# Edge network: keys evicted ahead of a norm, the rectifier in pieces inside a chain, and a quarter of a product on GpSimd

## What was changed

In the edge network only. ScalarE evicts the first half of the next group's keys (`take_q(i + 1, 0)`) before it norms head 3, where it did so after. VectorE's rectifier, one operation on 128x1024 elements ahead of the chain, becomes eight operations on 128x128, each put between a chain step and its `settle`; the message is announced after the last. Two waits of the chain move, and one step (`d2` squared) moves ahead of the reduction. VectorE's product covers three of the four tiles; GpSimd multiplies the fourth, behind the gather of the next group and ahead of its affine, and VectorE waits for it (`last_product`) ahead of the fourth tile's statistics.

```diff
@@ -358,6 +358,7 @@
         gm_ready = sem("gm_ready")
         o_done = sem("o_done")
         o_taken = sem("o_taken")
+        last_product = sem("last_product")
         chain2 = sem("chain2")
         sums1 = sem("sums1")
         added1 = sem("added1")
@@ -696,8 +697,9 @@
                 dve.wait_ge(kv_in[s], 64 * (k + 1))
                 dve.wait_ge(keys_in[s], 16 * (k + 1))
                 dve.wait_ge(q_out, 2 * (g + 1))
-                V.tensor_tensor(halves(pair[s][:, :, D:PAIR]), halves(pair[s][:, :, D:PAIR]),
-                                q.unsqueeze(2).to_broadcast([P, G, 2, H * D]), ALU.mult).then_inc(products, 1)
+                own = halves(pair[s][:, 0:G - 1, D:PAIR])
+                V.tensor_tensor(own, own, q[:, 0:G - 1, :].unsqueeze(2).to_broadcast([P, G - 1, 2, H * D]),
+                                ALU.mult).then_inc(products, 1)
 
             def turn_hot(g):
 
@@ -734,15 +736,23 @@
                     gate_m(0)
                 if now[0]:
                     stats(2)
+                    dve.wait_ge(last_product, i + 1)
                     stats(3)
                 if now[1]:
                     gate_m(1)
-                if now[4]:
-                    dve.wait_ge(y_affine, 2 * (i - 3))
-                    V.scalar_tensor_tensor(y[z], y[z], 0.01, y[z], ALU.mult, ALU.max).then_inc(msg_ready, 1)
 
 
                 n = [0]
+                piece = Q // 8
+
+                def leaky(part):
+                    if now[4]:
+                        if part == 0:
+                            dve.wait_ge(y_affine, 2 * (i - 3))
+                        own = y[z][:, part * piece:(part + 1) * piece, :]
+                        done = V.scalar_tensor_tensor(own, own, 0.01, own, ALU.mult, ALU.max)
+                        if part == 7:
+                            done.then_inc(msg_ready, 1)
 
                 def small_step(ins):
                     ins.then_inc(chain1, 1)
@@ -753,35 +763,45 @@
 
                 if now[0]:
                     dve.wait_ge(stats1, Q * (i + 1))
-                if now[3]:
-                    dve.wait_ge(o_taken, 2 * (i - 2))
+                else:
+                    after(dve, chain1, i * CH)
                 root = rstd[z]
                 if now[2]:
                     dve.wait_ge(normed, Q * (i - 1))
                 small_step(V.tensor_tensor(d2, st[:, :, 1], st[:, :, 4], ALU.subtract))
                 small_step(V.tensor_tensor(sm, st[:, :, 1], st[:, :, 4], ALU.add))
                 small_step(V.scalar_tensor_tensor(m2, st[:, :, 2], P * EPS1, st[:, :, 5], ALU.add, ALU.add))
+                settle()
+
+                small_step(V.scalar_tensor_tensor(d2, d2, P / 4.0, d2, ALU.mult, ALU.mult))
+                if now[3]:
+                    dve.wait_ge(o_taken, 2 * (i - 2))
                 small_step(V.tensor_reduce(var[:, Q:2 * Q], o_sq[odd], AX, ALU.add))
                 settle()
-
-                small_step(V.scalar_tensor_tensor(d2, d2, P / 4.0, d2, ALU.mult, ALU.mult))
-                settle()
                 small_step(V.tensor_tensor(var[:, 0:Q], d2, m2, ALU.add))
+                leaky(0)
                 settle()
                 small_step(V.tensor_scalar(root.bitcast(I32), var.bitcast(I32), -0.5, MAGIC, ALU.mult, ALU.add))
+                leaky(1)
 
                 settle()
                 small_step(V.scalar_tensor_tensor(u, root, 1.0, root, ALU.mult, ALU.mult))
+                leaky(2)
                 settle()
                 small_step(V.tensor_tensor(u, u, var, ALU.mult))
+                leaky(3)
                 settle()
                 small_step(V.scalar_tensor_tensor(u, u, -10.0 / 3.0, u, ALU.add, ALU.mult))
+                leaky(4)
                 settle()
                 small_step(V.scalar_tensor_tensor(root, u, 5.0, root, ALU.add, ALU.mult))
+                leaky(5)
                 settle()
                 small_step(V.scalar_tensor_tensor(u, root, -0.5 * 0.375 ** 3 * P ** 0.5, root, ALU.mult, ALU.mult))
+                leaky(6)
                 settle()
                 small_step(V.tensor_tensor(u, u, var, ALU.mult))
+                leaky(7)
                 settle()
                 small_step(V.scalar_tensor_tensor(root, u, 1.5 * 0.375 * P ** 0.5, root, ALU.add, ALU.mult))
                 settle()
@@ -983,6 +1003,7 @@
 
                 act.wait_ge(q_done, 2 * g + j + 1)
                 after(act, products, g)
+                after(act, last_product, g)
                 A.activation(q[:, 2 * j:2 * j + 2, :].rearrange("p t n -> p (t n)"), psum[:, 7, :],
                              ACT.Copy).then_inc(q_out, 1)
 
@@ -1039,10 +1060,10 @@
                     norm(i - 1, (s + 3) % U, odd, 2)
                 if now[5]:
                     take_sums()
+                if inside or i + 1 < NG:
+                    take_q(i + 1, 0)
                 if now[1]:
                     norm(i - 1, (s + 3) % U, odd, 3)
-                if inside or i + 1 < NG:
-                    take_q(i + 1, 0)
                 if now[1]:
                     sigmoid(2)
                 if now[2]:
@@ -1453,7 +1474,7 @@
                         for s in range(U):
                             if s == U // 2 and (inside or blk + 1 < NBK):
                                 next_block(blk + 1, (r + 1) % 2, landed, copied)
-                            body(blk * U + s, s, idx_blk[r][:, s * G:(s + 1) * G])
+                            body(blk * U + s, s, idx_blk[r][:, s * G:(s + 1) * G], blk)
                         if not inside and blk + 1 == NBK:
                             break
                 next_block(0, 0, landed, copied)
@@ -1491,15 +1512,28 @@
 
             Q = G * H
 
-            def sweep1(g, s, idx):
+            def product(g, slot, blk):
+
+                pool.wait_ge(kv_in[slot], 64 * (blk + 1))
+                pool.wait_ge(keys_in[slot], 16 * (blk + 1))
+                pool.wait_ge(q_out, 2 * (g + 1))
+                own = pair[slot][:, G - 1, D:PAIR].rearrange("p (a n) -> p a n", a=2)
+                K.tensor_tensor(own, own, q[:, G - 1, :].unsqueeze(1).to_broadcast([P, 2, H * D]),
+                                ALU.mult).then_inc(last_product, 1)
+
+            def sweep1(g, s, idx, blk):
                 z = s % 2
                 after(pool, normed, Q * (g - 3))
                 after(pool, xt_turned, g - 3)
                 gather(pair[s][:, :, 0:ROW1], table1, idx, kv_in[s])
+                if not isinstance(g, int) or g >= 1:
+                    product(g - 1, (s + U - 1) % U, blk if s else blk - 1)
                 if not isinstance(g, int) or g >= 5:
                     affine(g - 5, 1 - z)
             blocks(sweep1, kv_in, idx_ready, 2)
             for g in range(NG, NG + 5):
+                if g == NG:
+                    product(NG - 1, (NG - 1) % U, (NG - 1) // U)
                 affine(g - 5, (g - 5) % 2)
```

## What the kernel has to compute

```python
for h in range(4):
    K_v = x @ Kv2v[h];  V_v = x @ Vv2v[h]
    K_E = edge_feature @ Ke2v[h];  V_E = edge_feature @ Ve2v[h]
    q_i = K_v[dst]
    alpha = concatenate([q_i * K_v[src], q_i * K_E], axis=1) * scale   # 128 wide
    gate = sigmoid(_ln(alpha, ln_g[h], ln_b[h]))
    m = concatenate([V_v[src], V_E], axis=1)
    m = (m @ Wu[h] + bu[h]) * gate
    m = _leaky(_ln(m @ Wm[h] + bm[h], mln_g[h], mln_b[h]))             # 64 wide
    heads.append(segment_sum(m, dst, num_segments=n))
out = concatenate(heads, axis=1) @ Wc + bc
```

## Baseline

| what | before |
|---|---|
| time, median of 3 | 12400.16 us |
| profiled execution: its time, its span | 12403.94 us, 12402.1 us |
| TensorE matmul busy, whole span | 9426.5 us (76%) |
| VectorE busy | 8554.8 us (69%) |
| ScalarE busy | 6685.0 us (54%) |
| GpSimd busy | 6548.5 us (53%) |
| granted TensorE clock, mean | 0.978 |

### Its profile

How to read it: one execution, slowest core, us unless ns; L and a number is a source line. 1 busy time by engine, 2 the same in 40 slices (tenths; PEclk the granted TensorE clock), 3 DMA queues, 4 the chain that set the end, 5 groups by cost and what they waited for, 6 DMA issues and landing times.

```text
span 12402.1 us, 195341 instructions
## 1 busy us (share of the span) xinstructions
PE 9426.5 (76%) x48422; PEld 6119.9 (49%) x48423; DVE 8554.8 (69%) x19173; ACT 6685.0 (54%) x13488; POOL 6548.5 (53%) x4199
## 2 busy tenths in 40 slices
PE   1344444444446799999999999999999997769996
PEld 1233333333322566666666666666666665333222
DVE  4233333333311799999999999999999998047896
ACT  0111111111100488888888888888888886026442
POOL 1588888888840366666666666666666664000000
PEclk9999999999999799999999999999999998989997
DMA  9866666666678455555555555555555553869663
GB/s 412 257 163 150 152 150 151 150 152 152 149 234 337 153 152 152 152 152 152 152 152 152 152 152 152 152 152 152 152 152 152 152 152 109 355 255 358 206 218 118
DMA packets 1446102, 2253.42 MB, mean 182 GB/s; under 512 B 352561, under 2 KB 981762, under 8 KB 1432131
## 3 DMA queue, kind: packets, MB, share of 16 engines
q1 hardware_dynamic: 1129144, 1975.67, 48.0%
q0 software_dynamic: 312672, 272.36, 13.6%
q10 hardware_dynamic: 4144, 3.51, 0.1%
HBM read 1758.01 MB, written 492.97 MB: 181 GB/s over the span
## 4 chain that ended last, share of the span: by engine, by line
PE 42%; POOL 15%; ACT 15%; issue 12%; DMA 8%; DVE 3%; SPq 3%; ACTq 1%; DVEq 0%; POOLq 0%; PEldq 0%
POOL adj L1473 14%; ACT arena L1014 8%; PE psum L1274 6%; PE psum L1259 6%; PE psum L1248 5%; PE psum L1345 5%; DMA arena<-adj 5%; PE psum L1240 4%; PE psum L1214 4%; SPq L1520 3%; ACT acc L1005 3%; DMA adj<-put_val,put_idx 3%; PE psum L1390 2%; PE psum L1266 2%; ACT arena L986 2%
## 5 line engine op out<-in xcount | busy, mean ns | idle before, releaser
L1473 POOL DMA_INDIRECT adj<-put_val,put_idx x1616 | 2640.7, 1634 | 842.6 <-issue 477.2
L1155 PE MATMUL psum<-ke,arena 64*128 64x256 f32 x3232 | 1451.8, 640 | 1883.2 <-DMA arena<-in_edge_t 1883.2
L1014 ACT ACTIVATE arena<-arena 128x128 f32<-128x128 f32 x6464 | 2624.5, 501 | 19.1 <-DVE arena L788 9.1
L1434 POOL DMA_INDIRECT arena<-table,idx_blk x1616 | 1938.1, 1199 | 451.3 <-issue 409.3
L1155 PEld LDWEIGHTS psum<-ke,arena 64*128 64x128 f32 x3232 | 1041.6, 330 | 2292.9 <-issue 2025.9
L971 ACT ACTIVATE arena<-psum 128x512 f32<-128x512 f32 x808 | 482.5, 597 | 2921.5 <-PE psum L1155 2611.7
L1486 POOL TENSOR_TENSOR arena<-arena,mg 128x1024 f32<-128x1024 f32 x404 | 953.6, 2360 | 1973.7 <-DVE arena L800 1973.7
L1248 PE MATMUL psum<-arena,wvu 128*128 128x512 f32 x3232 | 1655.3, 594 | 0.0
L1259 PE MATMUL psum<-wm,arena 128*128 128x64 f32 x12928 | 1616.3, 278 | 0.0
L1259 PEld LDWEIGHTS psum<-wm,arena 128*128 128x128 f32 x12928 | 1505.4, 192 | 183.3 <-issue 181.5
L1020 ACT ACTIVATE arena<-psum,cols 128x512 f32<-128x512 f32 x1616 | 1263.2, 782 | 495.0 <-PE psum L1240 494.6
(11 more groups left out here) (218 smaller groups left out, 12787.6 us busy)
## 6 DMA issues: line engine op xcount, KB each, us to landing
arena<-adj SPq DMA_DIRECT2D x192, 1568.0 KB, 12.5
arena<-adj SPq DMA_DIRECT2D x336, 896.0 KB, 4.7
kept_keys<-arena SPq DMA_DIRECT2D x404, 512.0 KB
arena<-kept_keys SPq DMA_DIRECT2D x404, 512.0 KB
arena<-table1q SPq DMA_DIRECT2D x1616, 128.0 KB
adj<-arena SPq DMA_DIRECT2D x98, 1568.0 KB
arena<-in_edge_t SPq DMA_DIRECT2D x808, 128.0 KB
kept_hot<-arena SPq DMA_DIRECT2D x404, 256.0 KB
```

What stands on the lines that cost most here:

```text
L1014: A.activation(to, at_, ACT.Identity, bias=shift[z][:, n:n + 1], scale=rstd[z][:, n:n + 1]).then_inc(normed, 1)
L1155: last = M.matmul(psum[:, 2 + 2 * z + j, t * H * D:(t + 1) * H * D], edge0[z][:, 2 * j + t, :], ke[D:P, :], start=True, stop=True)
L1434: K.indirect_dma_start(out=dst[:, t, :], out_offset=None, in_=table, in_offset=bass.IndirectOffsetOnAxis(ap=idx[:, t:t + 1], axis=0)).then ...
L1473: K.indirect_dma_start(out=adj, out_offset=bass.IndirectOffsetOnAxis(ap=put_idx[s][:, j:j + 1], axis=0), in_=put_val[s][:, j:j + 1], in_of ...
```

## Measured

The kernel now needs 1.8% less time.

| | before | after |
|---|---|---|
| time, median | 12399.56 us (12395.85 to 12402.57, 4 runs) | 12181.1 us (12173.49 to 12186.92, 4 runs) |
| ratio, 95% interval | | 0.9822 (0.981 to 0.9834) |
| one group, mean of 393 distances from product to product | 15.52 us | 14.95 us |

The kernel became 218 us faster. The stage has 403 distances from one product to the next; the first ten, at its start, are left out of the mean. The gain comes from the edge network: the two profiled executions differ by 225.6 us, and 393 x (15.520 - 14.952) = 223 us of that lie in these distances.

The account below looks back on a forecast made before the run. Three engines were nearly full, none alone setting the pace; with TensorE's gap closed, its dense 14.74 us becomes the floor. A group at 14.80 instead of 15.52 us saves 404 x 0.72 = 290 us: 12,110 us, range 12,020 to 12,270.

Parts of the forecast that it names:

- a forecast 290: Edge network stage: a group at 14.80 us, 404 groups x 0.72 us saved, gives 290 us.
- TensorE's gap: Ahead of the second expansion, 0.78 us a group waiting for ScalarE's eviction of the first keys; earlier eviction closes it.
- what must follow: VectorE, 29.39 us busy of 31.05 over two groups, must also get shorter once TensorE's dense work is the floor.
- The floor: TensorE's dense work in an edge network group, 14.74 us, sets the pace once the keys are there in time.
- ScalarE fits: ScalarE's 13.74 us a group loses its slack almost wholly with the earlier eviction; 0.2 us is left.
- The pieces: Rectifier pieces in VectorE's chain: 0.30 us a step with a piece, together 0.65 us more, against 1.14 saved.
- VectorE's need of 14.05 us: VectorE's time a group after the change: about 15.52 - 0.53 - 0.45 - 0.5 = 14.05 us.
- a quarter of the product: VectorE's 2.28 us product loses about 0.53 us a group, with GpSimd multiplying the fourth tile.
- the sentence on the slower side: VectorE's product and GpSimd's multiply both slowed by half, pieces 0.4 us: VectorE over 15.9 us, 12,550 us; slower 0.06.
- the rest of my sum: VectorE's other subtractions a group: 0.45 us wait for GpSimd ahead of the rectifier, and 0.5.
- 4.8 us of idle time a group: GpSimd idled this long for VectorE; it was to take about 1.2 us of multiply there.

## Looking back

### Why the prediction was right, and where a step of it failed

The forecast was 12,110 us within 12,020 to 12,270. The measured time is 12181.1 us: faster as forecast, inside the range, with 218 us gained of a forecast 290.

**The main cause.** Two closed loops of almost the same length, 15.53 and 15.41 us a group, stood side by side, and the change opened both. One runs through TensorE and ScalarE (second expansion, turns and sigmoids, norms, and last the eviction of the keys that the next second expansion needs); the other through VectorE and GpSimd (scaling, affine, rectifier, chain, gates, product). With the eviction moved alone the kernel took 12359.24 us, 43 us less than the 12402.0 us of before; with the rectifier in pieces alone 12411.84 us, no change; with both 12106.52 us, 295 us less. Either alone leaves the other loop at 15.41 or 15.53 us a group; both together bring the group to 14.78 us. The kernel before, at 15.52, went by the longer loop, the one through TensorE and ScalarE. I had TensorE's gap as the cost and VectorE as what must follow; that neither alone would give more than 43 us, the forecast did not say.

**The floor was right.** I took 15.52 - 0.78 = 14.74 us, TensorE's work without its gap, as the floor. With the rectifier in pieces and the keys early, and GpSimd's multiply left out or moved one gather earlier, a group takes 14.78 and 14.75 us, with TensorE busy 3984 us of 4000.

**ScalarE fits, was right.** I left it 0.2 us. It evicts the keys ahead of head 3's norm, and in the kernel after the second expansion still starts without a gap in the matmuls.

**The pieces cost what was forecast.** A step of the chain with an eighth of the rectifier in it was sized at 0.30 us from the statistics' 0.20 us; it took 0.30 us.

**The step that failed: VectorE's need of 14.05 us.** I subtracted a quarter of the product, 0.53 us, for GpSimd's multiply. Moved to GpSimd, the quarter cost instead: the product of three tiles took 2.45 us against 2.28 us for four, 0.17 us more in place of 0.53 us less, a term wrong by 0.70 us. The reason is that VectorE's product and GpSimd's multiply, both with two operands from SBUF, don't run together. GpSimd's multiply started 0.47 us ahead of the product and lasted 1.28 us, and VectorE did its 1.63 us of work after that. With the multiply one gather earlier the product took 1.75 us, which is the 0.53 us less that I had counted on, and the kernel 12104.3 us; with the multiply left out and all four tiles on VectorE the kernel took 12106.5 us. I named this collision in the sentence on the slower side, as both slowed by a half; in fact the multiply was not slowed (1.28 us beside the product, 1.27 us clear of it) and the product stood until it was done. The price that the forecast put on it does not add up either: 14.05 us, 8 x 0.10 for dearer pieces and half of 1.75 for the product give about 15.7 us, not over 15.9, and 12,480 us instead of 12,550. A second term was missing: the rectifier no longer holds VectorE until GpSimd's add is finished, so the chain's first small step runs into that add and takes 0.60 instead of 0.18 us, another 0.42 us. Together 14.05 + 0.70 + 0.42 = 15.17 us; the median distance was 14.87, so the rest of my sum was 0.3 us too high. That the time still fell inside the range is in part luck: the quarter had the wrong sign, but VectorE had been given 0.7 us of room below the floor, and the rest was too high by 0.3.

**What sets the pace in the kernel after.** Not TensorE (busy 98.9%), and not VectorE by itself, though it has no idle time. It is a loop through GpSimd, whose 4.8 us of idle time a group I had taken as room for the multiply: product's end to the scaling 0.53 us, scaling 1.21, 0.08 to GpSimd's affine, affine 4.80, four gathers and the multiply 6.62, and 1.63 from the multiply's end to the product's end, together 14.87 us (medians). In 379 of 382 groups the product ended 1.6 us after the multiply.

**Where the 75 us went.** The kernel after takes 12181.1 us, the one without GpSimd's multiply 12106.5 us. Counted on the 393 distances between products against those of the kernel with the early multiply (77 us in sum): the usual distance is 14.87 us against 14.75 us (some 46 us); 47 distances are about 0.28 us longer still (13 us; they go with products of 2.7 to 2.8 us, behind a multiply that ended 0.37 us late). Every late multiply lies in a pass in which GpSimd also copies the indices of the next block, and the third gather's issue ahead of it took 1.57 us instead of 1.37 in nearly all of them; only half of the passes with such a copy are late, and why half was not settled. Then three are about 5.9 us longer (18 us), which the last section shows. Only the first two are shown to hang on the collision, since they are gone once the multiply is moved.

**Not separated.** GpSimd's multiply was not tried on the kernel before by itself, and the first step was held (0.53 to 0.60 us) in every kernel that had the pieces; in the kernel with the early multiply, at 14.75 us, it costs nothing, since VectorE has slack. The two moved waits and the moved step of the chain went along with the pieces in every run, so what they are worth by themselves is not shown.

### What to carry to other kernels

A gap on the busiest engine is worth its length only if no other loop is as long. Before two fixes are judged, follow each engine's chain once round the pipeline until it meets itself, and compare the lengths: here each fix alone gave 43 and 0 us, and both 295 us. Work moved from VectorE to GpSimd cost time here while it ran beside a VectorE operation with two SBUF operands (12181.1 us with it, 12106.5 without), and gained only 2 us once clear of it; first look for a stretch in which VectorE reads PSUM or one operand, and put it there. An instruction that is longer than its elements explain, and ends a fixed time after another engine's, is a wait that the busy columns hide.

### What the runs showed of the hardware that was not expected

GpSimd can be the one that is held up, and in a gather's issue too. VectorE's 1.75 us product stretched a gather's issue on GpSimd from 0.95 to 2.56 us. The kernel before has the same with its rectifier, also with two SBUF operands, in the timeline:

```profile
8009.57 1.23 DVE L742 SCALAR_TENSOR_TENSOR arena<-arena 128x1024 f32<-128x1024 f32 x1 [0.34 <-POOL arena L1489]
...
8009.83 1.84 POOL L1434 DMA_INDIRECT arena<-table,idx_blk  x1 [0.16 <-issue]
...
8011.98 0.96 POOL L1434 DMA_INDIRECT arena<-table,idx_blk  x1 [0.30 <-issue]
```

The first gather of the group takes 1.84 us beside the rectifier, the next 0.96. With the rectifier in pieces one gather of four takes 1.37 us instead.

Three times in the profiled execution of the kernel after a group took 20.7 us instead of 14.9. The windows view around one of them (columns as above):

```profile
6620.00:6628.00 8.00, 7.49 (x43) 5.16 (x42) 7.89 (x35) 7.98 (x18) 6.86 (x6) 1.00 0.37 105
6628.00:6632.00 4.00, 4.00 (x23) 3.65 (x23) 4.00 (x4) 3.13 (x9) 1.28 (x1) 0.68 0.83 259
6632.00:6636.00 4.00, 4.00 (x16) 3.01 (x15) 2.22 (x9) 1.18 (x2) 3.18 (x2) 0.50 0.40 134
6636.00:6640.00 4.00, 4.00 (x25) 2.73 (x24) 3.48 (x15) 3.08 (x9) 3.47 (x3) 0.97 0.13 38
```

The granted clock of TensorE falls from 1.00 to 0.50, that is from 2.4 to 1.2 GHz, for some 7 us; in the 8 us ahead of it the engine was busy for 7.49 us. ScalarE then waits once more for 2.6 us, put down to something outside its engine. The kernel before (TensorE 95% busy) shows no such group, nor does the one with the keys' eviction alone. The two kernels that keep TensorE busier still, 99.6%, show none among their 393 distances, but each has one at the start of the stage, in the sixth distance: 20.5 us with the multiply left out and 19.7 us with it early. The kernel with the pieces alone, 95% busy, has one there as well, 19.5 us. With the multiply left out:

```profile
4232.00:4236.00 4.00, 4.00 (x18) 3.65 (x18) 4.00 (x7) 1.34 (x4) 0.55 (x1) 0.50 0.55 164
```

These are single profiled executions. TensorE's busy share over the stage alone does not explain the falls, and their cause stays open.
